# Edge softmax by scans, fewer bias products, high halves first, and a new order of issue

**Profile.** The page is one execution under the profiler, slowest core; times in us unless marked ns, Lnnn a source line. Parts: engine busy times, 40 slices in busy tenths (PEclk is TensorE's granted clock), DMA queues, the critical chain, the costliest instruction groups (busy, mean ns, idle before and its releaser), DMA issues.

```text
span 451.0 us, 8542 instructions; the slowest of 8 cores (447.3 to 451.0 us)
## 1 busy us (share of the span) xinstructions
PE 413.1 (92%) x2014; PEld 330.0 (73%) x2014; DVE 339.2 (75%) x882; ACT 313.1 (69%) x631; POOL 189.1 (42%) x171
## 2 busy tenths in 40 slices
PE   2868999999999986899799899999999999899997
PEld 1756778887888775778578577788878877578885
DVE  3787998998867757666756547888888887788764
ACT  2257887887577575787486366658867565599884
POOL 3043557455322322112425212556546667343563
PEclk9996999999999999999999989999999999899999
DMA  7950310021100391000200003335363310030501
GB/s 216 334 188 4 112 44 11 1 95 43 31 1 1 102 309 57 1 1 2 94 2 0 1 1 97 70 56 156 31 157 75 70 49 0 3 94 4 164 25 47
DMA packets 11121, 31.01 MB, mean 69 GB/s; under 512 B 1281, under 2 KB 1921, under 8 KB 9410
## 3 DMA queue, kind: packets, MB, share of 16 engines
q1 hardware_dynamic: 11074, 30.47, 24.3%
HBM read 29.81 MB, written 0.66 MB: 68 GB/s over the span
## 4 chain that ended last, share of the span: by engine, by line
PE 74%; DVE 10%; issue 5%; ACT 4%; DMA 4%; POOL 1%; DVEq 1%; ACTq 0%; SPq 0%; POOLq 0%
PE group_psum L948 9%; PE group_psum L1175 8%; PE group_psum L1177 8%; PE group_psum L1176 8%; PE group_psum L949 8%; PE group_psum L950 8%; PE group_psum L1422 2%; DMA small_high<-group_rows 1%; PE group_psum L1428 1%; DMA small_raw<-group_rows 1%; PE group_psum L735 1%; PE group_psum L2003 1%; PE group_psum L2010 1%; PE group_psum L570 1%; PE group_psum L1415 1%
## 5 line engine op out<-in xcount | busy, mean ns | idle before, releaser
L1132 POOL TENSOR_TENSOR group_hid_low<-group_work,group_hid_high 128x512 fp32r<-128x512 f32 x88 | 123.2, 1403 | 155.5 <-ACT group_hid_high L1115 155.3
L1115 ACT ACTIVATE group_hid_high<-group_work 128x512 fp32r<-128x512 f32 x176 | 107.2, 626 | 23.4 <-DVE group_work L1102 17.4
L1065 ACT ACTIVATE group_psum<-group_psum,constants 128x512 f32<-128x512 f32 x80 | 52.2, 655 | 30.4 <-PE group_psum L950 29.9
L948 PE MATMUL group_psum<-tokens_high,big_high 128*128 128x512 f32 x128 | 53.8, 421 | 2.9 <-DVE group_work L1099 2.0
L1175 PE MATMUL group_psum<-group_hid_high,big_high 128*128 128x512 f32 x128 | 52.0, 406 | 0.0
L949 PE MATMUL group_psum<-tokens_low,big_high 128*128 128x512 f32 x128 | 50.9, 398 | 0.0
L950 PE MATMUL group_psum<-tokens_high,big_low 128*128 128x512 f32 x128 | 50.9, 398 | 0.0
L1177 PE MATMUL group_psum<-group_hid_high,big_low 128*128 128x512 f32 x128 | 50.7, 396 | 0.0
L1176 PE MATMUL group_psum<-group_hid_low,big_high 128*128 128x512 f32 x128 | 50.5, 394 | 0.0
L1130 DVE SCALAR_TENSOR_TENSOR group_hid_low<-group_work,group_hid_high 128x512 fp32r<-128x512 f32 x56 | 46.1, 827 | 1.3 <-ACT group_hid_high L1115 1.3
L549 POOL TENSOR_TENSOR group_rstd<-group_var_eps,norm_minus_half 128x4 f32<-128x4 f32 x16 | 17.0, 1063 | 57.4 <-DVE group_minus_mean L526 57.4
(11 more groups left out here) (291 smaller groups left out, 957.9 us busy)
## 6 DMA issues: line engine op xcount, KB each, us to landing
big_raw<-in_experts SPq DMA_DIRECT2D x8, 1024.0 KB, 12.8
small_raw<-group_rows SPq DMA_DIRECT2D x27, 256.0 KB, 5.2
small_high<-group_rows SPq DMA_DIRECT2D x27, 256.0 KB, 4.3
mid_raw<-in_lstm SPq DMA_DIRECT2D x2, 1024.0 KB, 22.2
mid_raw<-in_experts SPq DMA_DIRECT2D x2, 1024.0 KB, 7.1
small_raw<-in_experts SPq DMA_DIRECT2D x1, 1024.0 KB, 4.9
constants<-in_constants SPq DMA_DIRECT2D x1, 972.5 KB, 8.2
x_all<-in_x SPq DMA_DIRECT2D x2, 256.0 KB, 5.8
```

Of the source, the lines that this page charges most:

```text
L948: pe.matmul(bank, w.high[:, mix.first(k)], high_x, start=True, stop=False)
L1065: act.activation(mix.raw_hidden(k), mix.product(k), mix.layer.act, bias=mix.bias(k)).then_inc(mix.hid_ready, 1)
L1115: act.activation(mix.halves(k)[0], mix.hidden(k), ACT.Relu if mix.rectified[k] else ACT.Copy).then_inc(mix.high_ready, 1)
L1132: return engine.tensor_tensor(low, mix.hidden(k), high.bitcast(F32), ALU.subtract)
```

**Starting point.**

| what | value |
|---|---|
| time, median of 3 | 452.52 us (452.25 to 453.06) |
| the profiled execution's own time | 452.57 us |
| its span on the slowest core | 451.0 us |
| TensorE busy | 413.1 us (92%) |
| VectorE busy | 339.2 us (75%) |
| ScalarE busy | 313.1 us (69%) |
| GpSimd busy | 189.1 us (42%) |
| chain that ended last: TensorE, VectorE, issue, ScalarE, DMA | 74%, 10%, 5%, 4%, 4% |
| granted TensorE clock of this core | 0.985 of full speed |

**Task.**

```python
x = x + L0_gnn(ln(x));  x = x + L0_ffn(ln(x))   # attention over adj;   8 experts, hidden 512, relu
x = x + L1_gnn(ln(x));  x = x + L1_ffn(ln(x))   # two convolutions and four LSTMs over windows of 1..4 nodes
                                                # 8 experts, hidden 128, gelu; L1_ffn(t) = t + sum_e c_e * y_e
x = x + L2_gnn(ln(x));  x = x + L2_ffn(ln(x))   # softmax over edges;   16 experts, hidden 256, relu, layer norm behind
x = x + L3_gnn(ln(x));  x = x + L3_ffn(ln(x))   # three hop products;   8 experts, hidden 256, gelu

# every expert part: two experts of each token have a weight c_e other than zero
y_e = act(t @ w1[e] + b1[e]) @ w2[e] + b2[e]

# LSTM step
g = x_t @ Wih.T + h @ Whh.T + bias

# the softmax over edges of L2_gnn: 256 edges, 4 heads, grouped by source node
e_t = einsum(leaky_relu(Q[src] + K[dst]), a) + log(adj[src, dst] + 1e-8)
m = segment_max(e_t, src);  ex = exp(e_t - m[src]);  denom = segment_sum(ex, src)
attn = ex / denom[src]
Y = segment_sum(attn * V[dst], src)
```

**Patch.** Edge softmax: scores are made with the 16 rows (graph by head) on partitions and the 256 edges along them. A scan forward and a scan backward give each edge the maximum of its source node, and after the exponential two more give it the sum. Maximum, exponential and sum stay in that form; then sums and exponentials are turned to edge rows, where the sum is inverted and multiplied in. The tables keep two rows of flags instead of a turned matrix of last edges, and make the logarithm in the new form.

Biases: the high and low half of an expert layer's output bias lie in one tile against weights repeated three times, so one product adds them. The residual of layer 1's expert part is added to `x` by GpSimd instead of by two products with the identity. Of the LSTM's biases those of the first step, and all for windows of one, come with ScalarE's tanh; TensorE adds the others over narrower columns.

Order: a down product's two passes over the high half come first and wait for it alone; the same for the first up product of a mixture and the tokens. The two up banks change places, `TURNS` is new (its text is left out here), and so is `PRODUCTS`.

```diff
-            for rows in (self.high, self.low):
-                pool.tensor_scalar(rows[:, :], self.chip.const("ident"), 0.0, None, ALU.mult).then_inc(self.step, 1)
+            pool.tensor_scalar(self.rows[:, :], self.chip.const("ident"), 0.0, None, ALU.mult).then_inc(self.step, 1)
...
-            dve.tensor_tensor(self.low[0:MOST, :], self.raw, self.high[self.same, :].bitcast(F32), ALU.subtract)\
+            dve.wait_ge(self.step, self.before + 3)
+            dve.tensor_tensor(self.rows[self.LOW:self.LOW + MOST, :], self.raw, self.rows[self.same, :].bitcast(F32), ALU.subtract)\
...
+    def pool(self, pool, t):
+        if t == 1 and self.added:
+            x = self.chip.group(self.norm.g)
+            self.norm.wait_xn(pool)
+            pool.tensor_tensor(x, x, self.side.xn[:, :], ALU.add).then_inc(self.added, 1)
...
+            if self.added:
+                act.wait_ge(self.added, 1)
...
-            twice = side.weights_twice[:, :].rearrange("p (b n e) -> p b n e", b=GB, n=2)[:, :, :, 0:E]
-            first, second = (hot[:, :, i, :].unsqueeze(2).to_broadcast([P, GB, 2, E]) for i in range(2))
-            then(dve.tensor_tensor(twice, first, second, ALU.add))
+            thrice = side.weights_thrice[:, :].rearrange("p (b n e) -> p b n e", b=GB, n=4)[:, :, 0:3, 0:E]
+            first, second = (hot[:, :, i, :].unsqueeze(2).to_broadcast([P, GB, 3, E]) for i in range(2))
+            then(dve.tensor_tensor(thrice, first, second, ALU.add))
...
         if k == 0:
-            mix.routing.wait_tokens(pe)
+            mix.routing.wait_tokens_high(pe)
...
         pe.matmul(bank, w.high[:, mix.first(k)], high_x, start=True, stop=False)
-        pe.matmul(bank, w.high[:, mix.first(k)], low_x, start=False, stop=False)
-        pe.matmul(bank, w.low[:, mix.first(k)], high_x, start=False, stop=True).then_inc(mix.up_ready, 1)
+        pe.matmul(bank, w.low[:, mix.first(k)], high_x, start=False, stop=False)
+        if k == 0:
+            mix.routing.wait_tokens_low(pe)
+        pe.matmul(bank, w.high[:, mix.first(k)], low_x, start=False, stop=True).then_inc(mix.up_ready, 1)
...
-            for half in (mix.biases.high, mix.biases.low):
-                pe.matmul(bank, half[:, :], chip.own_weights[mix.g][:, :], start=(half is mix.biases.high), stop=False)
-            if mix.layer.residual != "plain":
+                chip.edges.adj_sums.wait_taken(pe)
+            pe.matmul(bank, mix.biases.rows[:, :], chip.own_weights[mix.g][:, :], start=True, stop=False)
+            if mix.layer.residual == "layernorm":
                 for tokens in (chip.tokens_high, chip.tokens_low):
                     pe.matmul(bank, chip.ident_r[:, :], tokens[mix.g][:, :], start=False, stop=False)
+        high, low = mix.halves(k)
+
+        pe.wait_ge(mix.high_ready, mix.units + k + 1)
+        pe.matmul(bank, w.high[:, mix.second(k)], high, start=False, stop=False)
+        pe.matmul(bank, w.low[:, mix.second(k)], high, start=False, stop=False)
         mix.wait_low(pe, k)
-        high, low = mix.halves(k)
-        pe.matmul(bank, w.high[:, mix.second(k)], high, start=False, stop=False)
-        pe.matmul(bank, w.high[:, mix.second(k)], low, start=False, stop=False)
-        pe.matmul(bank, w.low[:, mix.second(k)], high, start=False, stop=(k == mix.K - 1)).then_inc(mix.down_ready, 1)
+        pe.matmul(bank, w.high[:, mix.second(k)], low, start=False, stop=(k == mix.K - 1)).then_inc(mix.down_ready, 1)
...
+    def bias(self, j):
+        return self.chip.layer_one.bias[:, self.column(j):self.column(j) + 1]
+
+    def bias_by_pe(self, j, first):
+
+        return self.p > 1 and (j in (self.O, self.F) if first else j in (self.G, self.I))
 
     def high_products(self, pe, gates, first, last):
         for j in gates:
+            biased = self.bias_by_pe(j, first)
+            if biased:
+                column = self.column(j)
+                pe.matmul(self.bank(j, first, last), self.chip.lstm_bias_rows[:, :],
+                          self.chip.lstm_selector[:, column:column + 1].to_broadcast([P, (last - first) * self.width]),
+                          start=True, stop=False, skip_group_check=True)
             for w_half in range(2):
                 pe.matmul(self.bank(j, first, last), self.weight(0, w_half, j),
-                          self.inputs[0][:, first * self.width:last * self.width], start=False, stop=False,
-                          skip_group_check=True)
+                          self.inputs[0][:, first * self.width:last * self.width], start=(w_half == 0 and not biased),
+                          stop=False, skip_group_check=True)
...
-                self.add_biases(pe, (self.G, self.I, self.O, self.F))
             else:
 
                 pe.wait_ge(self.step, self.steps[0] - 3)
-                self.add_biases(pe, (self.G, self.I, self.F))
-                pe.wait_ge(self.step, self.steps[0] - 1)
-                self.add_biases(pe, (self.O,))
...
-                    act.activation(self.value(first), self.bank(first), ACT.Tanh).then_inc(self.taken, 1)
+                    act.activation(self.value(first), self.bank(first), ACT.Tanh, bias=self.bias(first)).then_inc(self.taken, 1)
...
-            link(dve.tensor_tensor(self.last_of, self.at_src, self.is_last, ALU.mult))
-            self.ready_to_turn = self.links
+            link(dve.memset(self.barred[:, 0:1], 0.0))
+            link(dve.memset(self.kept[:, 0:1], 0.0))
+            link(dve.tensor_scalar(self.barred[:, 1:], self.is_last, FAR, None, ALU.mult))
+            link(dve.tensor_scalar(self.kept[:, 1:], self.is_last, -1.0, 1.0, ALU.mult, ALU.add))
...
+                at = (b % 2) * EDGES
+                mm = pe.matmul(self.scored.psum[0:ROWS, 0:EDGES], table.heads[:, b * ROWS:(b + 1) * ROWS],
+                               self.leaky[b // 2][:, at:at + EDGES], start=(b == 0), stop=(b == GB - 1))
+            mm.then_inc(self.scored.filled, 1)
+        if t == 10:
+            self.valued.wait_taken(pe)
+            for e, fill in enumerate(self.at_edge):
+                fill.wait_free(pe)
+                pe.matmul(fill.psum[:, :], tile_of(table.at_dst, e), self.values[:, :], start=True, stop=True)\
+                    .then_inc(fill.filled, 1)
+        if t == 13:
+            pe.wait_ge(self.exp_ready, self.n + 1)
+            self.turned_back.wait_free(pe)
+            self.wait_step(pe, self.TOTAL)
+            for n, rows in enumerate((self.whole, self.shifted)):
                 for e in range(ET):
-                    at = (b % 2) * EDGES + e * P
-                    column = (e * GB + b) * HEADS
-                    mm = pe.matmul(self.scored.psum[:, column:column + HEADS], self.leaky[b // 2][:, at:at + P],
-                                   table.heads[:, :], start=True, stop=True)
-            mm.then_inc(self.scored.filled, 1)
-        if t == 9:
-            self.scored.wait_taken(pe)
-            self.turned_scores.wait_free(pe)
-            for e in range(ET):
-                mm = pe.transpose(self.turned_scores.psum[0:ROWS, e * P:(e + 1) * P], self.score[:, e, :], ident)
-            mm.then_inc(self.turned_scores.filled, 1)
-        if t == 11:
-            pe.wait_ge(self.step, self.at(1))
-            self.turned_back.wait_free(pe)
-            for e in range(ET):
-                mm = pe.transpose(self.turned_back.psum[:, e * ROWS:(e + 1) * ROWS], self.running[:, e * P:(e + 1) * P],
-                                  ident[0:ROWS, 0:ROWS])
+                    column = (n * ET + e) * ROWS
+                    mm = pe.transpose(self.turned_back.psum[:, column:column + ROWS], rows[:, e * P:(e + 1) * P],
+                                      ident[0:ROWS, 0:ROWS])
             mm.then_inc(self.turned_back.filled, 1)
-        if t == 13:
-
-            self.turned_back.wait_taken(pe)
-            self.of_node.wait_free(pe)
-            for e in range(ET):
-                mm = pe.matmul(self.of_node.psum[:, 0:ROWS], table.last_t[:, e, :], self.running_t[:, e, :],
-                               start=(e == 0), stop=(e == ET - 1))
-            mm.then_inc(self.of_node.filled, 1)
-        if t == 15:
-            self.of_node.wait_taken(pe)
-            self.to_edges(pe, self.of_edge)
-        if t == 17:
-            pe.wait_ge(self.exp_ready, self.n + 1)
-            self.sum_node.wait_free(pe)
-            for e in range(ET):
-                mm = pe.matmul(self.sum_node.psum[:, 0:ROWS], table.src_t[:, e, :], self.shifted[:, e, :], start=(e == 0),
-                               stop=(e == ET - 1))
-            mm.then_inc(self.sum_node.filled, 1)
...
-        if t == 19:
-            self.sum_node.wait_taken(pe)
-            self.to_edges(pe, self.sum_edge)
...
-            for e in range(ET):
-                op = dve.tensor_scalar(self.score[:, e, :], self.scored.psum[:, e * ROWS:(e + 1) * ROWS],
-                                       table.log_adj[:, e:e + 1], None, ALU.add)
-            op.then_inc(self.scored.taken, 1)
```

(104 more changed lines are left out.)

161 lines of the change are left out of this document (68 added, 93 removed).

**After the run.** New time over old: 1.0113, so slower.

The kernel got slower: 457.68 us (median of 6, 456.38 to 474.13) against 452.71 us for the kernel before, ratio 1.0113, 95% interval 1.0089 to 1.0137. Medians here are of all executions; the ratios leave out those that were longer on one half of the chip at a lower clock, or over 1.5% longer than the fastest of the same kernel.

What follows compares the result with a forecast made beforehand. TensorE was taken to bound most of the kernel, resting only beside the LSTMs and the edge stage. From 452.5 us, 7 for products, 1 for latency and 0.5 for order came off: 444.0 us, between 438.5 and 449.5.

Steps and rivals of the forecast that it cites:

- What the change removes, 9.2 us of product time net: On TensorE: LSTM bias products 3.9 us, output bias and identity 2.8, edge steps 4, less 1.5 for seven more fillers.
- Product time that is removed mostly comes off the end, three quarters of it, 7 us: Whole kernel: of 9.2 us net, 7 us counted, because part of it lies where TensorE rests.
- The new score products were put at 1.88 us: Edge scores: eight 256-column records estimated at 1.88 us against 1.68 before, taken as costing the same.
- Latency of the edge stages, some 3 us shorter each: Each loses five TensorE-VectorE round trips of about 1.2 us, gains three scans of 0.68; 1 us counted in all.
- 0.5 us from the new order: Gain given to waiting for high halves alone with the new order; little is freed where TensorE never rests.
- Filler products give back 1.5 us: On TensorE: seven more filler products cost 1.5 us of the removed product time if nothing hides them.
- The way to slower: a scan or GpSimd's addition put ahead of work that TensorE needs: LSTM and edge stretches: new waits at engines working strictly in order outweigh the gain, 455 us; chance of slower 0.06.

**Why the prediction was wrong.**

The prediction was 444.0 us, 8.5 less than before; measured were 457.68 us against 452.71 (ratio 1.0113).

The main cause: the kernel with the change wins time in its first half and loses more in the second, where TensorE's granted clock falls in stretches that TensorE bounds, and where the new order put a 1024 KB load among row transfers that TensorE was waiting for. Up to the first group's edge scores the mean core is 3.8 us ahead (233.3 us for 237.1), with 5.4 us less product time. Between the edge scores of the two groups five cores fell to half the clock at 259 to 262 us and took 38.1 to 39.3 us; the other three took 36.0 to 36.1, the kernel before 36.5 to 36.9. From there to the end the mean core took 179.4 us for 175.6, although another 2.1 us of product time are gone.

Two experiments give the size. With the load issued early alone, the kernel's ratio to the kernel before went from 1.0113 to 1.0055; with 11 filler products added to that, which took away the falls at 262 and 381 us, from 1.0055 to 0.9967. The second step is less sure than its interval (0.9942 to 0.9993): with two executions of 458 us that the ratio leaves out, and whose clock was not low, it ends at 0.999. Both together make up for the loss, but they don't bring the 8.5 us that were forecast. Part of the rest is not the clock's: on the one core that kept its full clock the last part still took 177.1 us, where the fastest cores before took 174.6; with the load early two such cores took 175.9 and 176.5. What is left of it stays open. Whether such fillers would make the kernel before faster too was not tried, so it isn't shown that the falls came with the new order alone; the kernel before had falls between 258 and 262 us too, on four cores and shorter (3.4 us, not 6.8 to 10.2).

The Trainium skill says, on the page "TensorE: Matmul & The Clock Gate", section "Part 1: The HAM clock gate", that the default state of the array is throttled and activity releases the throttle; the trace agrees, as on core 7 after:

```profile
256.00:262.00 6.00, 4.47 (x21) 2.64 (x20) 0.71 (x7) 4.66 (x11) 2.42 (x3) 0.97 0.00 1
262.00:268.00 6.00, 6.00 (x20) 5.15 (x20) 3.89 (x22) 3.53 (x7) 1.01 (x1) 0.50 0.00 0
268.00:274.00 6.00, 6.00 (x31) 3.75 (x30) 3.70 (x6) 3.98 (x8) 1.16 (x2) 0.96 0.09 26
```

Behind 6 us in which TensorE was busy for 4.47 the clock is at half, and back at full behind 6 us in which it never rested.

- *What the change removes, 9.2 us of product time net.* Nearly right. Counted by the regular distance of each shape, TensorE's work fell by some 8 us, from about 351 to 343. The new score products were put at 1.88 us and took 1.89; the 0.2 us by which they are dearer than the old ones, 1.68, was left out of the sum.
- *Product time that is removed mostly comes off the end, three quarters of it, 7 us.* This is the step that failed. Up to the first group's edge scores it held, 3.8 us for 5.4 us removed; behind them 2.3 us of product time went and the mean core took longer than before. The step took TensorE's full stretches for the rule and asked only whether removed work lay where the engine rests; it put the granted clock at nothing. The falls at 259 to 262 us alone cost 2.0 to 3.2 us on each of five cores.
- *The same step, in the old order.* It failed there too, and for a reason that is open. With the LSTM's biases in part moved to ScalarE's tanh and nothing else, the kernel before had 3.9 us less product time and took 2.8 us more, 455.64 us (ratio 1.0068), with the clock of the LSTM stretch at 0.83 on seven cores instead of 0.94 to 1.00. With the removed products issued again and their results overwritten, the clock was back at 1.00 and the time was still 455.20 us (1.0046). So the clock isn't shown to be what cost there; the 24 narrower products left in (2.6 us), the bias in the tanh and the moved waits are not ruled out. In the kernel with the change the clock from 170 to 200 us is 1.00 on all cores, so this loss of clock isn't its own. With everything but the edges changed, under the unchanged old string of letters, the time was 458.15 us (ratio 1.0131).
- *Latency of the edge stages, some 3 us shorter each.* Half of it: from the addition of the scores to the weighing 12.0 us instead of 13.5. The scans cost what one had cost before, 0.67 us, except for the first, 1.20 us.
- *0.5 us from the new order.* Wrong in sign and size where it was tested: the place of the one load alone costs 0.6%, 2.6 us.
- *Filler products give back 1.5 us.* Taken as a pure cost of 0.22 us each. Eleven more of them, in the right places, saved 4.0 us by the ratios (1.0055 to 0.9967), less with the two executions named above.
- *The way to slower: a scan or GpSimd's addition put ahead of work that TensorE needs.* The direction was named, not the mechanism. In the kernel after it was SyncE's order, and the clock. With all parts forced into the old order (471.87 us) TensorE stood behind such a step, 5.3 us behind a table step of VectorE.
- *The time of one core for the time of the chip.* The sum was made for a typical core. One core of the profiled execution never lost its clock and had a span of 445.1 us; the time lies 1.6 us above the slowest span, so eight such cores would give some 446.7 us, an estimate, still 2.7 above the forecast. The slowest of eight had 454.8. The mean core got slower too, 451.7 us for 449.3, and the spread doubled, from a standard deviation of 1.5 to 3.4 us.

Open stays what the fewer output bias products, the residual on GpSimd, high halves first and the changed banks do, each by itself: together with the LSTM biases they took 458.15 us, against 455.64 for those alone. Open stays too why the last part takes longer even at full clock, and what the scans are worth in an order made for them without the rest.

**What to carry to other kernels.**

Before removing small products from a stage in which TensorE waits for other engines, look at the granted clock in that stage and behind it, on every core: they may be what keeps it up. A filler can then take their place, but measure whether it pays: in one stage here it brought the clock back and not the time, in two other places it brought both. Look at where a fall stands; at nearly the same mean clock, spans went with it by 0.7 us per hundredth in the kernel before and by 3.9 in the one after. That this is because it fell beside VectorE's table work before, and in TensorE's full stretches after, is argued from the traces, not tested. When a hand-made order is changed, read the order of DMA issues on its own: a weight load that nobody needs yet belongs ahead of the small transfers that an engine waits for, as early as its buffer is free. And compare two kernels at a mark in the middle: a single sum hides a half that gained what was forecast.

**What the runs showed that was not expected.**

- More useless work made a kernel faster whose TensorE is busy for 90%: 11 products of 0.22 us for a gain of 0.9% by the ratios (intervals 1.0035 to 1.0074 and 0.9942 to 0.9993), and of about half a per cent, not clear of the noise, with two more executions counted in.
- No long rest is needed for a fall: on a core that fell at 262 us, TensorE was busy for 4.47 of the 6 us before, with no rest over 0.8 us in the 18 us before. In the kernel before the same core was busy for 3.73 of the same 6 us, with rests up to 0.89 us, and kept its clock.
- One execution has cores that fall and cores that never do, with the same program and nearly the same times up to that point: 0.83 and 1.00 from 260 to 280 us, 451.0 and 445.1 us at the end.
- A row of 256 KB that was issued 0.4 us ahead of a 1024 KB load took 10.13 us to land, where the median was 3.6. The same row took 7.38 us without the load near it, so the load is at most part of why.
